# An image's average and attention computed inside the loop, one image ahead

## What was changed

The average of image b+1 is computed while image b is in the loop: in chunks 1 to 4 two pieces of 512 columns each are loaded into `gbuf` and `sq` and summed by ScalarE at slots 10 and 11. The attention of image b+1 is computed in chunk 5, at slots 24 to 30 on TensorE, ScalarE and VectorE. Image 0 is read in eight pieces ahead of the weights and treated ahead of the loop. The gate moves from VectorE's slot 25 to slot 23, and the product with `center`, the square, the variance and its root that follow it move one slot up each. The square of the output projection is written to `sq` instead of `y`, so `y_gate` waits for `out_mm` instead of `o_done`. The sigmoids are written with Exp and a reciprocal. The diff, cut:

```diff
-PE_Y, PE_GC, PE_VAR = 19, 25, 28
+PE_Y, PE_GC, PE_VAR = 19, 24, 27
 ACT_XZ, ACT_DBL, ACT_SP, ACT_DT, ACT_OUT = 5, 9, (12, 13, 14), 17, 23
-ACT_CONV, ACT_GELU, ACT_SQ, ACT_RSTD = 18, 21, 27, 30
-DVE_NORM, DVE_Y1, DVE_DT, DVE_Y0, DVE_GATE = 0, 8, 16, 24, 25
+ACT_CONV, ACT_GELU, ACT_SQ, ACT_RSTD = 18, 21, 26, 29
+DVE_NORM, DVE_Y1, DVE_DT, DVE_Y0, DVE_GATE = 0, 8, 16, 24, 23
...
+POOL_CHUNKS, POOL_SLOTS, ATT_CHUNK = (1, 2, 3, 4), (10, 11), CH - 3
+ATT_FC, ATT_H, ATT_MM, ATT_SUM, ATT_EXP, ATT_WTS = 24, 25, 26, 27, 29, 30
...
         def _(sp_e):
+            for k in range(CH):
+                sp_e.dma_start(o[:, k * T:(k + 1) * T], x_d[0, :, k * T:(k + 1) * T]).then_inc(image_in, 16)
...
 
-            def load_image(b, k):
-                sp_e.dma_start(xp[k], x_d[bass.ds(b, 1)].rearrange("o c l -> (o c) l")).then_inc(xpool_loaded[k], 16)
-
-
-            load_image(0, 0)
-            load_image(1, 1)
-            with sp_e.Fori(1, B // 2, 1) as h:
-                for k in range(2):
-                    sp_e.wait_ge(pool_done, 2 * h + k - 1)
-                    sp_e.sem_inc(wait_taken, 1)
-                    load_image(2 * h + k, k)
+            def load_pool(b, c):
+                sp_e.wait_ge(x1_done, b * CH + c + 2)
+                sp_e.sem_inc(wait_taken, 1)
+                for k, dst in enumerate((gbuf, sq)):
+                    col = (2 * POOL_CHUNKS.index(c) + k) * T
+                    sp_e.dma_start(dst[:], x_d[bass.ds(b + 1, 1), :, col:col + T].rearrange("o c l -> (o c) l")
+                                   ).then_inc(pool_in, 16)
...
             def chunk(b, c, end):
                 if c + 2 < end:
                     load_x(b, c + 2)
+                if c in POOL_CHUNKS and end > CH:
+                    load_pool(b, c)
                 if c + 1 < end:
...
                     store(b)
 
-            sp_e.wait_ge(batch_done, 1)
             load_x(0, 0)
...
         def _(pe):
             pe.wait_ge(w_loaded, 16 * n_weights)
 
-            pe.wait_ge(pool_done, B)
-            mm(pp[0:AA, 0, 0:B].rearrange("a (h k) -> a h k", k=2), w["fc_wT"][:], pooled.rearrange("p k h -> p h k"),
-               start=True, stop=True).then_inc(setup_pe, 1)
-            pe.wait_ge(setup_dve, 3)
-            mm(pp[:, 0, 0:B], w["ch_wT"][:], h_att, start=True, stop=True).then_inc(setup_pe, 1)
-            for b in range(B):
-                last = mm(pp[:, 1, 13 * b:13 * b + 13], hrep[:, b, :], w["spke_wT"][:], start=(b == 0), stop=True,
-                          skip_group_check=True)
-            last.then_inc(setup_pe, 1)
+            def att_hidden(b):
+                pe.wait_ge(pool_done, CH * (b + 1))
+                mm(pp[0:AA, 1, 0:CH], w["fc_wT"][:], part[:], start=True, stop=True).then_inc(att_pe, 1)
+
+            def att_heads(b):
+                pe.wait_ge(att_act, 3 * b + 2)
+                mm(pp[:, 1, 16:18], w["ch_wT"][:], hrep[:, 0:2], start=True, stop=True, skip_group_check=True)
+                mm(pp[:, 1, 32:45], hrep[:], w["spke_wT"][:], start=True, stop=True,
+                   skip_group_check=True).then_inc(att_pe, 1)
 
             def conv(b, c, t0, t1):
...
-
+                    if c == ATT_CHUNK and end > CH:
+                        if u == ATT_FC:
+                            pe.wait_ge(o_done, b * CH + c)
+                            att_hidden(b + 1)
+                        if u == ATT_MM:
+                            att_heads(b + 1)
+
+            att_hidden(0)
+            att_heads(0)
...
             act.wait_ge(w_loaded, 16 * n_weights)
             act.wait_ge(consts_ready, 4)
 
-            with act.Fori(0, B // 2, 1) as h:
-                for k in range(2):
-                    act.wait_ge(xpool_loaded[k], 16 * h + 16)
-                    A(xp[k], xp[k], ACT.Identity, scale=1.0 / L, accum_out=pooled[:, k, bass.ds(h, 1)]).then_inc(pool_done, 1)
...
+            def pool_part(src, k):
+                A(src, src, ACT.Identity, scale=1.0 / L, accum_out=part[:, k:k + 1]).then_inc(pool_done, 1)
+
+            def att_relu(b):
+                act.wait_ge(att_pe, 2 * b + 1)
+                A(h_att[:, 0:CH], pp[0:AA, 1, 0:CH], ACT.Identity, accum_out=h_att[:, CH:CH + 1]).then_inc(att_act, 1)
+                act.wait_ge(att_act, 3 * b + 1)
+                A(hrep[:], h_att[:, CH:CH + 1].to_broadcast([AA, P]), ACT.Relu, scale=bn_s[:, 2:3],
+                  bias=bn_s[:, 3:4]).then_inc(att_act, 1)
+
+            def att_exp(b):
+                act.wait_ge(att_dve, 3 * b + 3)
+                A(ke, s13[:, 9:13], ACT.Exp, bias=kmx, accum_out=ksum)
+                A(e9, s13[:, 0:9], ACT.Exp, scale=-1.0)
+                A(ech, pp[:, 1, 16:17], ACT.Exp, scale=-1.0, bias=nch_b[:]).then_inc(att_act, 1)
...
             def square(b, c):
                 act.wait_ge(gc_done, b * CH + c + 1)
+                if not (isinstance(b, int) and b * CH + c < 3):
+                    act.wait_ge(o_done, b * CH + c - 2)
                 A(sq[:], pp[:, 2, :], ACT.Square).then_inc(sq_done, 1)
...
                 A(o[:, c * T:(c + 1) * T], pp[:, 1, :], ACT.Identity, accum_out=osum[:, 0, c:c + 1])
-                A(y[:, 0, :], pp[:, 1, :], ACT.Square, accum_out=osum[:, 1, c:c + 1]).then_inc(o_done, 1)
+                A(sq[:], pp[:, 1, :], ACT.Square, accum_out=osum[:, 1, c:c + 1]).then_inc(o_done, 1)
...
             def make_diag(b):
+                act.wait_ge(att_done, b + 1)
                 for k in range(TAPS):
-                    last = A(diag[:, k, :], w["ident"][:], ACT.Identity,
-                             scale=wts[:, bass.ds(b, 1), k:k + 1].rearrange("p o k -> p (o k)"))
+                    last = A(diag[:, k, :], w["ident"][:], ACT.Identity, scale=wts[:, k:k + 1])
...
+                    if c in POOL_CHUNKS and end > CH and u in POOL_SLOTS:
+                        k = POOL_SLOTS.index(u)
+                        if k == 0:
+                            act.wait_ge(pool_in, 32 * (b * len(POOL_CHUNKS) + c))
+                        pool_part((gbuf, sq)[k][:], 2 * POOL_CHUNKS.index(c) + k)
+                    if c == ATT_CHUNK and end > CH:
+                        if u == ATT_H:
+                            att_relu(b + 1)
+                        if u == ATT_EXP:
+                            att_exp(b + 1)
...
+            act.wait_ge(image_in, 16 * CH)
+            for k in range(CH):
+                pool_part(o[:, k * T:(k + 1) * T], k)
             act.wait_ge(batch_done, 1)
             act.preload_act_table_set(LN_EXP)
+            att_relu(0)
+            att_exp(0)
...
             v.memset(x1[:, 0:1], 0.0).then_inc(batch_done, 1)
-            dve.wait_ge(t_done, setup_t)
             dve.wait_ge(batch_done, 1)
+
+            def att_sums(b):
+                dve.wait_ge(att_pe, 2 * b + 2)
+                v.tensor_tensor(s13, pp[:, 1, 32:45], w["spke_b"][:], ALU.add).then_inc(att_dve, 1)
+                dve.wait_ge(att_dve, 3 * b + 1)
+                v.tensor_reduce(kmx, s13[:, 9:13], AX.X, ALU.max).then_inc(att_dve, 1)
+                dve.wait_ge(att_dve, 3 * b + 2)
+                v.tensor_scalar(kmx, kmx, -1.0, None, ALU.mult).then_inc(att_dve, 1)
+
+            def att_weights(b):
+                acc = pp[:, 1, 64:64 + TAPS]
+                dve.wait_ge(att_act, 3 * b + 3)
+                v.tensor_scalar(chs, ech, 1.0, ksum, ALU.add, ALU.mult).then_inc(att_step, 1)
+                dve.wait_ge(att_step, 7 * b + 1)
+                v.tensor_scalar(den9, e9, 1.0, chs, ALU.add, ALU.mult).then_inc(att_step, 1)
+                v.tensor_scalar(acc, w["od"][:, 0, :], ke[:, 0:1], None, ALU.mult).then_inc(att_step, 1)
+                dve.wait_ge(att_step, 7 * b + 2)
+                v.reciprocal(den9, den9).then_inc(att_step, 1)
+                for k in range(1, KK):
+                    dve.wait_ge(att_step, 7 * b + 3 + k)
+                    v.scalar_tensor_tensor(acc, w["od"][:, k, :], ke[:, k:k + 1], acc, ALU.mult, ALU.add).then_inc(att_step, 1)
+                dve.wait_ge(att_step, 7 * b + 7)
+                v.tensor_tensor(wts[:], acc, den9, ALU.mult).then_inc(att_done, 1)
 
             def gate(b, c):
...
                 dve.wait_ge(sum_done, (b * CH + c) * QUADS + NQ * (d + 1))
                 dve.wait_ge(z_done, 2 * (b * CH + c) + d + 1)
                 if d == 0 and not (isinstance(b, int) and b * CH + c == 0):
-                    dve.wait_ge(o_done, b * CH + c)
+                    dve.wait_ge(out_mm, b * CH + c)
                 v.tensor_tensor(y[:, d, :], ps_acc[:], sz[:, c % 2, d, :], ALU.mult).then_inc(yz_done, 1)
...
+                        if u == ATT_SUM:
+                            att_sums(b + 1)
+                        if u == ATT_WTS:
+                            att_weights(b + 1)
                     if c == CH:
...
 
+            att_sums(0)
+            att_weights(0)
```

(32 more changed lines are left out.)

## The program it belongs to

```python
pooled = x.mean(axis=(2, 3))
h = relu((pooled @ fc_w.T - bn_mean) * (bn_gamma / sqrt(bn_var + BN_EPS)) + bn_beta)
ch_att = sigmoid(h @ ch_w.T + ch_b)
sp_att = sigmoid(h @ sp_w.T + sp_b).reshape(B, 1, 1, 1, KS, KS)
ke_att = softmax(h @ ke_w.T + ke_b, axis=1).reshape(B, K, 1, 1, 1, 1)
agg_w = sum(ke_att * sp_att * od_weight[None], axis=1)
y = depthwise_conv3x3(x * ch_att[:, :, None, None], agg_w)
g = gelu(y @ b1_w.T + b1_b) * (y @ b2_w.T + b2_b)
x = x + layernorm_over_channels(g)
xh, z = split(x @ W_in)                 # per pixel
xh = silu(causal_conv_k2(xh))
dt_low, Bm, Cm = split(xh @ W_x);  dt = softplus(dt_low @ W_dt + b_dt)
h_t = exp(dt * A) * h_(t-1) + dt * B_t * x_t;  y_t = h_t . C_t + D * x_t
out = silu(group_norm((y * silu(z)) @ W_out)) + x
```

## The kernel as it stood

| what | value |
|---|---|
| time, median of 3 (lowest, highest) | 14764.8 us (14764.23, 14765.93) |
| the profiled execution's own time | 14764.73 us |
| its span | 14762.9 us |
| mean granted TensorE clock | 0.858 |
| GpSimd busy | 13802.9 us, 93% |
| VectorE busy | 13568.2 us, 92% |
| TensorE matmul busy | 10835.3 us, 73% |
| ScalarE busy | 10216.6 us, 69% |
| chain that ended last | GpSimd 68%, issue 28%, ScalarE 1%, DMA 1% |

### Its profile

The page is one execution under the profiler, slowest core; times in us unless marked ns, Lnnn a source line. Parts: engine busy times, 40 slices in busy tenths (PEclk is TensorE's granted clock), DMA queues, the critical chain, the costliest instruction groups (busy, mean ns, idle before and its releaser), DMA issues.

```text
span 14762.9 us, 147515 instructions
## 1 busy us (share of the span) xinstructions
PE 10835.3 (73%) x32388; PEld 3297.2 (22%) x32388; DVE 13568.2 (92%) x11492; ACT 10216.6 (69%) x16668; POOL 13802.9 (93%) x3076
## 2 busy tenths in 40 slices
PE   2777777777777777777777777777777777777776
PEld 0222222222222222222222222222222222222221
DVE  1999999999999999999999999999999999999999
ACT  5766766767676667667676676767676766766676
POOL 0999999999999999999999999999999999999999
PEclk9888888888888888888888888888888888888887
DMA  5555555555555555555555555555555555555554
GB/s 211 133 135 132 135 132 137 129 137 130 137 132 129 137 130 137 130 136 132 135 132 135 135 130 137 129 137 130 133 134 133 134 133 136 129 138 129 138 130 115
DMA packets 1035849, 1990.52 MB, mean 135 GB/s; under 512 B 120065, under 2 KB 121146, under 8 KB 1030714
## 3 DMA queue, kind: packets, MB, share of 16 engines
q1 hardware_dynamic: 1034810, 1979.41, 56.2%
HBM read 1626.62 MB, written 352.32 MB: 134 GB/s over the span
## 4 chain that ended last, share of the span: by engine, by line
POOL 68%; issue 28%; DMA 1%; ACT 1%; PE 0%; DVE 0%; POOLq 0%; SPq 0%; ACTq 0%; DVEq 0%
POOL hq L914 45%; POOL dbx L906 23%; DMA o<-in_x 1%; ACT o L502 0%; DVE hq L811 0%; POOLq L913 0%; SPq L199 0%; ACT L502 0%; POOLq L905 0%; PE pp L319 0%; PE pp L331 0%; SPq L193 0%; DVE dbx L798 0%; ACT ps_a L575 0%; DMA dtx_d<-sp 0%
## 5 line engine op out<-in xcount | busy, mean ns | idle before, releaser
L914 POOL TENSOR_TENSOR hq<-hq,c_rep 128x2048 f32<-128x2048 f32 x2048 | 9259.9, 4533 | 598.1 <-ACT carry L581 588.6
L811 DVE TENSOR_TENSOR_SCAN hq<-ps_a,carry,dbx 128x512 f32<-128x512 f32 x7168 | 8629.8, 1263 | 180.7 <-issue 101.4
L575 ACT ACTIVATE ps_a<-dt_rep,A_neg 128x512 f32<-128x512 f32 x8192 | 5589.2, 687 | 3852.1 <-DVE hq L811 3813.3
L906 POOL TENSOR_TENSOR dbx<-dtx_rep,b_rep 128x2048 f32<-128x2048 f32 x1024 | 4631.2, 4523 | 340.4 <-DMA dtx_rep<-dtx_d 340.4
L423 PE MATMUL ps_acc<-hq,dsum 128*32 128x512 f32 x16384 | 2337.2, 644 | 22.2 <-POOL hq L914 22.2
L798 DVE TENSOR_TENSOR dbx<-dtx_rep,ps_b 128x2048 f32<-128x2048 f32 x1024 | 2315.4, 2261 | 15.9 <-DMA dtx_rep<-dtx_d 15.9
L331 PE MATMUL pp<-xin,diag 128*128 128x504 f32 (+3 forms) x4608 | 2212.9, 608 | 13.9 <-ACT diag L606 13.9
L354 PE MATMUL pp<-gbuf,w_center 128*128 128x512 f32 x512 | 529.2, 1137 | 1487.7 <-DVE gbuf L764 1487.7
L367 PE MATMUL pp<-x,W_taps 128*128 128x512 f32 x768 | 643.4, 934 | 1197.0 <-DVE x L772 644.7
L411 PE MATMUL ps_b<-dbl,bsel 41*128 41x512 f32 x2048 | 1159.8, 646 | 228.8 <-DVE dbx L798 222.4
L811 DVE TENSOR_TENSOR_SCAN hq<-ps_a,dbx 128x512 f32<-128x512 f32 x1024 | 1179.7, 1204 | 15.3 <-ACT ps_a L575 15.3
(11 more groups left out here) (116 smaller groups left out, 10014.3 us busy)
## 6 DMA issues: line engine op xcount, KB each, us to landing
dt_rep<-dt_d SPq DMA_DIRECT2D x2048, 256.0 KB, 5.3
dtx_rep<-dtx_d SPq DMA_DIRECT2D x2048, 256.0 KB, 5.5
c_rep<-bc_d SPq DMA_DIRECT2D x1024, 256.0 KB, 5.4
b_rep<-bc_d SPq DMA_DIRECT2D x1024, 128.0 KB, 2.9
dt_d<-dt SPq DMA_DIRECT2D x256, 512.0 KB, 6.0
dtx_d<-sp SPq DMA_DIRECT2D x256, 512.0 KB, 2.8
out<-o SPq DMA_DIRECT2D x128, 512.0 KB, 2.7
xin<-in_x SPq DMA_DIRECT2D x192, 320.0 KB, 7.8
```

Of the source, the lines that this page charges most:

```text
L575: A(ps_a[:, i % RA, :], dt_rep[:, q // NQ, g, :], ACT.Exp, scale=A_neg[:, q // NQ, q % NQ, g:g + 1]).then_inc(exp_done, 1)
L811: v.tensor_tensor_scan(hq[:, q % HQ, g, :], ps_a[:, i % RA, :], dbx[:, slot(q), g, :], carry[:, q, g:g + 1] if c % CH else 0.0, ALU.mult, ...
L906: g.tensor_tensor(dbx[:, slot(q), :, :], dtx_rep[:, d, :, :], b_rep[:, c % 2, q % NQ // 2, :].unsqueeze(1).to_broadcast([P, DG, T]), ALU.m ...
L914: g.tensor_tensor(quad, quad, c_rep[:, c % 2, q % NQ, :].unsqueeze(1).to_broadcast([P, DG, T]), ALU.mult).then_inc(cmul_done, 1)
```

## On the chip

New time over old: 0.9752, so faster.

| kernel | median us (lowest, highest) | ratio to before, 95% interval |
|---|---|---|
| before, in the runs beside the changed kernel | 14765.36 (14764.23, 14766.47) | |
| changed | 14398.65 (14398.29, 14399.96) | 0.9752 [0.9735, 0.9769] |

A forecast was written before the change was run, and what follows sets the result against it. VectorE was taken to set the loop's pace until GpSimd bounds it at 53.95 us a chunk. From 14764.8 us, 218 us at the start and 211 us in the loop were subtracted: 14336 us, range 14240 to 14450 us.

The forecast's parts named there:

- The bound: Loop: VectorE sets the pace, GpSimd 0.48 us behind; GpSimd then bounds at 53.95 us a chunk, saving 3.8 us per image.
- The two waits of VectorE: Loop: the 235.6 us wait at the y gate goes; the 196.0 us wait at the norm nearly goes.
- The lead: Group norm: VectorE's remaining gain, about 1.2 us a chunk, less attention's cost, shortens GpSimd's wait by 3 us an image.
- The start: Before the loop: first diagonal weights come at 60 us instead of 277.8 us, so 218 us go, all exposed.
- The attention, the mis-sized term: VectorE in the loop: 11 tiny instructions and two round trips cost 4 us an image, taken from its lead.
- ScalarE: ScalarE in the loop: busy 69% of the span, its eight added reductions fall at slots where it has room.
- The strongest way to slower: Loop: added ScalarE work (8 us an image) and VectorE work (4 us) delay scans, no wait falls: 14919 us; slower 0.02.

## Afterwards

### Why the prediction was right, and which of its terms was mis-sized

The forecast was 14336 us in a range of 14240 to 14450 us. The measured 14398.65 us lies inside, 62.7 us above the likeliest value.

The main cause of the 366.7 us gained is that VectorE lost its waits in the loop: with the gate and what follows it moved up and the output's square moved out of `y`, and nothing else changed, the kernel before became 317.0 us faster. The second cause is the shorter start-up. Average and attention in the loop, which make the short start-up possible, cost 174.0 us of this again:

| part | us |
|---|---|
| gate and what follows two slots and one slot up, square moved (measured alone in the kernel before) | -317.0 |
| start-up: GpSimd's first operand arrives at 117.8 instead of 340.4 us | -222.6 |
| average and attention in the loop (changed kernel against the same without them) | +174.0 |
| sum | -365.6 |

That the sum comes out is partly by construction, as the first and the third part are differences of times and only the start-up is read from the trace. The difference of times for the start-up is 223.6 us: 14448.21 us with slots and square moved, 14224.64 us with the short start-up beside them and nothing of average or attention in the loop. Nor are the parts independent: undone in the changed kernel, slots and square are worth 14752.81 - 14398.65 = 354.2 us, not 317.0.

Point by point:

- **The bound.** The prediction had VectorE set the pace, with GpSimd 0.48 us behind in each chunk, so that time taken off VectorE would count until GpSimd is the bound at 53.95 us a chunk. That held: a plain chunk, one with neither group norm nor attention, went from 54.43 to 53.92 us, with no wait of GpSimd left in it.
- **The two waits of VectorE.** They were the wait for the output's square at the y gate (the product of the scans' sum with `silu(z)`) and the wait for the root at the norm. They were to go, and did: 235.6 us at the y gate, and at the norm 196.0 to 4.4 us. Not foreseen was that moving the slots alone shortens both: alone it gave 305 us, and the square's move alone 215 us, where both together give 317 us.
- **The lead.** The rest of VectorE's gain was to become a lead that shortens GpSimd's wait at the group norm. Before the attention's cost, the forecast held 3.8 us for plain chunks and 7 us for the lead, 10.8 us an image; slots and square without the attention gave 317.0 / 31 = 10.2 us. The size came out near, but the lead is not shown to be all of it. With the square's move alone, which left VectorE's waits inside the group norm as they were, GpSimd's wait there fell from about 15.7 to 12.4 us in an image. With the slots moved too it is 9.9 us, and there those waits of VectorE, 58.2 us in 32 images, had all but gone as well, which the forecast did not count.
- **The start.** Forecast 218 us, measured 222.6 us on GpSimd's first wait and 277.77 - 52.51 = 225.3 us on the first diagonal weights.
- **The attention, the mis-sized term.** The step that failed is "The attention costs VectorE 11 tiny instructions and two round trips, my estimate 4 us an image". They took 8.5 us an image of VectorE (193.6 us of instructions and 79.0 us of the two waits over 32 images), and 5.6 us an image in the whole time. One instruction on 9 elements of each partition, which goes from SBUF to SBUF, took 4.08 us on average instead of 0.23 us, as it stood until a product of GpSimd ended. With its result written to PSUM it took 0.23 us and the kernel 14267.98 us, 130.7 us or 4.2 us an image less. What is left of average and attention then costs 43.3 us, 1.4 us an image, where 4 us were allowed. The loop therefore gave 366.7 - 222.6 = 144 us and not 211 us. That the forecast value is missed by only 62.7 us is in part luck: a stall of 4.2 us an image that was not foreseen met an allowance that was 2.6 us too large for the rest.
- **ScalarE.** Its added work was said to have room. The measurement agrees: loads, reductions and all small instructions together are within those 1.4 us an image.

The strongest way to slower was that no wait falls and all added work delays scans. Without the slots' move part of that happens: with slots and square put back, the changed kernel took 14752.81 us, where the start-up's 224.7 us were nearly all lost again to 210.9 us more of GpSimd's waiting in the loop. So moving the attention into the loop gains 12.4 us on the old slots (14765.23 to 14752.81 us, a ratio whose interval reaches over 1), 49.6 us on the new ones (14448.21 to 14398.65 us), and 180.2 us on the new ones with the stall mended (14267.98 us). The two halves of the change belong together, and the stall took most of what the first half could have given.

The runs show what the stall depends on: in all 31 images of the loop it ended 0.03 us after a product of GpSimd; with GpSimd idle the instruction took 0.23 us; with a PSUM destination it took 0.23 us beside a busy GpSimd. The Trainium skill bears on the means. Its page "SBUF — State Buffer", section "Who interferes with whom", says that a VectorE instruction in a two-port mode contends with GpSimd and that whichever issues first holds the shared ports for its whole instruction, while the other stands. Its page "VectorE: DVE Perf Modes", section "What auto-detection actually checks", lets an instruction with a single source enter such a mode when source and destination are both in SBUF and their outermost dimensions of more than one element are both even or equal; here both have nine. The traces agree in those three places. They differ in one: in 12 of the 31 images VectorE's record begins 0.08 to 0.56 us before the end of one product of GpSimd, and VectorE then stands through the whole of the next product as well, though that one begins later. So the order in which the records begin does not settle who goes first. That the shared port is the means, as the page has it, no run here shows by itself.

### What to carry to other kernels

Where two engines are within 1% of each other, remove waits from the slower one and look at how much room the other leaves: here two waits of 1.7 us a chunk together gave 1.2 us a chunk, and either remedy alone most of that. Measure two remedies for the same engine apart, since their gains need not add: 305 and 215 us gave 317 us together. Give an instruction that can run early the place just ahead of one that must wait; here two thirds of a wait went with no semaphore changed. When small work is put beside a busy GpSimd, look at the mean duration of each tiny VectorE group, not only at idle time: here the stalled instruction counted as busy, and with its result sent to PSUM it took 0.23 us and the stall was gone.

### What the runs showed of the hardware that was not expected

- A VectorE scalar instruction from SBUF to SBUF on 128x9 float32 elements took 3402 to 5046 ns in each of 31 images, beside GpSimd's products of about 4.5 us. The same operation took 230 to 233 ns with GpSimd idle, and 229 to 231 ns written to PSUM.
- The stall can outlast the product that runs when it begins. In 12 of 31 images the instruction's record begins 0.08 to 0.56 us before the end of a product, and it ends 0.03 us after the end of the next one, 4.57 to 5.05 us later.
- Size seems to matter: the scalar instruction just ahead of it, on 128x1 elements and also from SBUF to SBUF, took 211 to 215 ns in all 32 of its runs, 31 of them while GpSimd ran a product (for one it began at 1333.67 us, GpSimd's at 1333.17). Why it was spared was not tried.
- The reciprocal behind it, SBUF to SBUF on nine elements, took 0.20 us, but GpSimd was idle at that moment in all 32 of its runs; whether it would stall is open.
